# Whitening of 32 images: one Newton step folded into the weights, transposes of 768 columns, and the last pair's stores on SyncE

### What is the reference?

```python
def _L0_conv_ref(x, weight1, bias1):           # x: (32, 256, 48, 48) f32, G = 32
    N, C, H, W = x.shape
    x1 = x.reshape(N, C // G, G, H, W).transpose(0, 2, 1, 3, 4).reshape(N, G, -1)
    mean = x1.mean(-1, keepdims=True)
    xc = x1 - mean
    M = xc.shape[2]
    cov = xc @ xc.transpose(0, 2, 1) / M + EPS * jnp.eye(G, dtype=x.dtype)
    decorr = isqrt_newton_schulz(cov, N_ITER)  # 10 steps: T = 0.5 (3 I - Z Y); Y = Y T; Z = T Z
    y = weight1 @ decorr @ xc + bias1
    return y.reshape(N, G, C // G, H, W).transpose(0, 2, 1, 3, 4).reshape(N, C, H, W)
```

### What was edited?

The step order changes. The last Newton step no longer updates Y and Z: its matrix T and the weight times Z come out of one product of 64 columns, VectorE makes two small matrices of it, and one product per half spreads them. The chain has 21 steps in place of 23. The product for the norm moves from slot 1 to slot 2 of round 0, VectorE's six operations on it from slot 1 to slot 4, and the next product from slot 3 to slot 5; on ScalarE the square root now comes behind the first eviction of the round. The mean goes to the bias by four small matmuls of their own and one VectorE operation at slot 0 of the round after. VectorE transposes 768 columns in slots 0 and 2 of a round in place of 384 in each of four. The last two images are stored through SyncE's queue, in the same parts as before (one for the first, three for the second).

```diff
-FOLD = NEXT_0 + 1 + 2 * (NEWTON - 1)
-SPREAD = FOLD + 1
-STEP_AT = {1: NORM, 3: NEXT_0} | {t + 1: t for t in range(NEXT_0 + 1, SPREAD + 1)}
-assert max(STEP_AT) == ROUNDS * SLOTS_A_ROUND - 1
+LAST = NEXT_0 + 1 + 2 * (NEWTON - 2)
+SPREAD = LAST + 1
+OFFSET_AT, NORM_AT, NORM_OUT_AT, NEXT_0_AT = 0, 2, 4, 5
+PE_AT = {NORM_AT: NORM} | {NEXT_0_AT + t - NEXT_0: t for t in range(NEXT_0, SPREAD + 1)}
+DVE_AT = {NORM_OUT_AT: NORM} | {NEXT_0_AT + t - NEXT_0: t for t in range(NEXT_0, SPREAD + 1)}
+assert max(PE_AT) == ROUNDS * SLOTS_A_ROUND - 1
 
 
 ASIDE = NEXT_0 + 8
-EXTRA = {t: 1 for t in range(ASIDE, ASIDE + 4)} | {NORM: 1}
-OPS = {t: 1 + EXTRA.get(t, 0) for t in range(NORM, SPREAD + 1)} | {GATHER: 4, NORM: 6, SPREAD: 2}
+EXTRA = {t: 1 for t in range(ASIDE, ASIDE + 3)} | {GATHER: 1, NORM: 1}
+OPS = {t: 1 + EXTRA.get(t, 0) for t in range(NORM, SPREAD + 1)} | {GATHER: 5, NORM: 6, LAST: 2}
 OPS_TOTAL = sum(OPS.values())
 STEPS = SPREAD + 1
 
-C_COV, C_REST, C_OUTER = 0, G, G + 4
-C_NORM, C_PRODUCT, C_NEXT, C_SPREAD, C_OFFSET = 0, 0, G, 2 * Q, 0
+C_COV, C_REST, C_MEANS, C_OUTER = 0, G, G + 2, G + 4
+C_NORM, C_PRODUCT, C_NEXT, C_SPREAD, C_OFFSET = 0, 0, Q, 3 * Q, 4 * Q
 YZ = G + Q
...
+        def store(engine, n, pieces, signals):
+
+            engine.wait_ge(y_read, IMAGE_PIECES * n + pieces.stop)
+            cols = slice(STRIP * pieces.start, STRIP * pieces.stop)
+            slot = xs[n % SLOTS]
+            engine.dma_start(out_v[n, :, 0, cols], slot[:, 0, cols]).then_inc(signals[0], 16)
+
+            for rows, channels in ((slice(0, HALF), slice(HALF, P)), (slice(HALF, P), slice(0, HALF))):
+                engine.dma_start(out_v[n, channels, 1, cols], slot[rows, 1, cols]).then_inc(signals[1], 16)
...
+            for n in range(IMAGES):
+                load(n)
+            for n in range(IMAGES - PAIR, IMAGES):
+                for q in range(0, IMAGE_PIECES, IMAGE_PIECES // PARTS[n]):
+                    store(sp, n, slice(q, q + IMAGE_PIECES // PARTS[n]), [stored_last] * 2)
+            sp.wait_ge(stored_last, 16 * 3 * sum(PARTS.values()))
...
-                    act.wait_ge(chain_dve, OPS_TOTAL * (c + 1))
+                    act.wait_ge(offset_dve, c + 1)
...
-                    if j == 1 and exists(c - 1):
+                    if j == 2 and exists(c - 1):
                         half_root(c - 1)
...
+                    if exists(c - 2):
+                        output(c - 2, 2 * j)
                     if j == 0 and exists(c - 1):
                         root(c - 1)
-                    if exists(c - 2):
-                        output(c - 2, 2 * j)
...
-            def transpose(n, k):
-
-                p, q, part = k * QUARTERS // TWELFTHS, k // 2, k % 2
-                if k % (TWELFTHS // QUARTERS) == 0:
-                    dve.wait_ge(centred, QUARTERS * n + p + 1)
-                if part == 0 and n > 0:
+            then(nc.vector.tensor_scalar(eye15_wide[:], eye_col[0:Q, :].unsqueeze(1).to_broadcast([Q, 2, G]), 1.5, None,
+                                         ALU.mult))
+            then(nc.vector.tensor_scalar(mean_mat[:], eye_col[:].unsqueeze(1).to_broadcast([P, 2, G]), 1.0 / SAMPLES,
+                                         None, ALU.mult))
+
+            def transpose(n, q):
+
+                h, at = q // PIECES, PIECE * (q % PIECES)
+
+                dve.wait_ge(centred, QUARTERS * n + (PIECE * (q % PIECES + 1) - 1) // QUARTER + ROW_PARTS * h + 1)
+                if n > 0:
 
                     dve.wait_ge(cov_done, IMAGE_PIECES * (n - 1) + q + 1)
-                h, at = k * TWELFTH // PIXELS, k * TWELFTH % PIXELS
-                nc.vector.transpose(xt[q][:, TILES // 2 * part:TILES // 2 * (part + 1), 0:CH],
-                                    xs[n % SLOTS][:, h, at:at + TWELFTH]).then_inc(transposed, 1)
+                nc.vector.transpose(xt[q][:, :, 0:CH], xs[n % SLOTS][:, h, at:at + PIECE]).then_inc(transposed, 1)
...
+                    link(nc.vector.tensor_copy(means[0:Q, c % 2, :], gather_ps[:, C_MEANS:C_MEANS + PAIR]))
...
-                elif t < FOLD:
-                    first = G if t == FOLD - 1 else 0
-                    link(nc.vector.scalar_tensor_tensor(out=yz[0:Q, first:YZ], in0=yz[0:Q, first:YZ], scalar=1.5,
-                                                        in1=following[:, first:YZ], op0=ALU.mult, op1=ALU.add))
-                elif t == FOLD:
-                    link(nc.vector.tensor_scalar(folded[:], product.unsqueeze(1).to_broadcast([Q, 2, G]),
-                                                 RSQ, None, ALU.mult))
+                elif t < LAST:
+                    link(nc.vector.scalar_tensor_tensor(out=yz[0:Q], in0=yz[0:Q], scalar=1.5, in1=following,
+                                                        op0=ALU.mult, op1=ALU.add))
+                elif t == LAST:
+
+                    weighted, product = product, chain_ps[0:Q, C_PRODUCT + G:C_PRODUCT + 2 * G]
+                    link(nc.vector.scalar_tensor_tensor(
+                        out=t_wide[:], in0=product.unsqueeze(1).to_broadcast([Q, 2, G]), scalar=-0.5, in1=eye15_wide[:],
+                        op0=ALU.mult, op1=ALU.add))
+                    link(nc.vector.scalar_tensor_tensor(
+                        out=folded[:], in0=weighted.unsqueeze(1).to_broadcast([Q, PAIR, G]), scalar=RSQ, in1=own,
+                        op0=ALU.mult, op1=ALU.mult))
...
-                    link(nc.vector.tensor_scalar(y_bias[:, c % 2, :], chain_ps[:, C_OFFSET:C_OFFSET + PAIR], -1.0,
-                                                 b_col[:, 0:1], ALU.mult, ALU.add))
...
+            def offset(c):
+
+                dve.wait_ge(offset_pe, c + 1)
+                nc.vector.tensor_scalar(y_bias[:, c % 2, :], chain_ps[:, C_OFFSET:C_OFFSET + PAIR], -1.0,
+                                        b_col[:, 0:1], ALU.mult, ALU.add).then_inc(offset_dve, 1)
...
-                    if s in STEP_AT and exists(c - 1):
-                        chain(c - 1, STEP_AT[s])
+                    if s == OFFSET_AT and exists(c - 2):
+                        offset(c - 2)
+                    if s in DVE_AT and exists(c - 1):
+                        chain(c - 1, DVE_AT[s])
...
-                        transpose(n, (4 * j + 8) % TWELFTHS + s % SLOTS_A_ROUND)
+                    if n < IMAGES and s % 2 == 0:
+                        transpose(n, (2 * j + 4) % IMAGE_PIECES + s % SLOTS_A_ROUND // 2)
...
-                elif t < FOLD - 1:
+                elif t < LAST:
                     ins = nc.tensor.matmul(chain_ps[0:Q, C_NEXT:C_NEXT + YZ], factor, both, start=True, stop=True)
-                elif t == FOLD - 1:
-                    ins = nc.tensor.matmul(chain_ps[0:Q, C_NEXT + G:C_NEXT + YZ], factor, z, start=True, stop=True)
-                elif t == FOLD:
-                    ins = nc.tensor.matmul(chain_ps[0:Q, C_PRODUCT:C_PRODUCT + G], z, w_t[:], start=True, stop=True)
+                elif t == LAST:
+                    ins = nc.tensor.matmul(chain_ps[0:Q, C_PRODUCT:C_PRODUCT + 2 * G], z, wyz[rows, 0:2 * G],
+                                           start=True, stop=True)
                 else:
                     for half in range(2):
-                        out_rows = slice(HALF * half, HALF * (half + 1))
-                        for i in range(PAIR):
-                            at = C_SPREAD + G * i
-                            nc.tensor.matmul(chain_ps[out_rows, at:at + G], pick[:, i].rearrange("p b g -> p (b g)"),
-                                             folded[:, 0, :], start=True, stop=True)
-                        ins = nc.tensor.matmul(chain_ps[out_rows, C_OFFSET:C_OFFSET + PAIR],
-                                               folded[:].rearrange("p b g -> p (b g)"), d_mask[:],
-                                               start=True, stop=True)
+                        ins = nc.tensor.matmul(chain_ps[HALF * half:HALF * (half + 1), C_SPREAD:C_SPREAD + PAIR * G],
+                                               t_wide[:].rearrange("p k g -> p (k g)"),
+                                               folded[:].rearrange("p i g -> p (i g)"), start=True, stop=True)
                 ins.then_inc(chain_pe, 1)
+
+            def offset(c):
+
+                pe.wait_ge(chain_dve, OPS_TOTAL * (c + 1))
+                for half in range(2):
+                    for i in range(PAIR):
+                        ins = nc.tensor.matmul(chain_ps[HALF * half:HALF * (half + 1), C_OFFSET + i:C_OFFSET + i + 1],
+                                               apply_w[:, c % 2, i].rearrange("p k g -> p (k g)"),
+                                               means[:, c % 2, i:i + 1], start=True, stop=True)
+                ins.then_inc(offset_pe, 1)
```

More of the change, by code:

```diff
@@ L25 @@
 SHIFT_PIXELS = PIXELS // 8
+PARTS = {IMAGES - 2: 1, IMAGES - 1: 3}
 PIECES = 3
@@ L43 @@
 QUARTERS = HALVES * ROW_PARTS
-TWELFTH = PIECE // 2
-TWELFTHS = 2 * IMAGE_PIECES
 BANK = 512
@@ L118, in whiten @@
         col = sb("col", [Q, 9])
```

(48 more changed lines are left out.)

21 lines of the change are left out of this document (11 added, 10 removed).

### What did one profiled run look like?

One profiled execution on the slowest core, in us unless ns is written; L12 is line 12 of the kernel. 1 busy time (PEld: TensorE's weight loads), 2 busy tenths in 40 slices (PEclk: granted clock), 3 DMA queues, 4 the chain that ended last, 5 costly groups with the idle time before them and its releaser, 6 DMA issues.

```text
span 461.0 us, 17013 instructions
## 1 busy us (share of the span) xinstructions
PE 379.3 (82%) x7392; PEld 271.3 (59%) x7392; DVE 329.4 (71%) x1033; ACT 332.9 (72%) x450; POOL 56.8 (12%) x108
## 2 busy tenths in 40 slices
PE   0868899898989899898989897989999897977700
PEld 0856766666657667675756665666767575633100
DVE  5767887797869777988868787779888786643000
ACT  5772478797969868787878787787878796455800
POOL 0000001111111111020111111111102011112500
PEclk9976999999999989999989999899999999999965
DMA  7999939999999999999999999999999666677990
GB/s 271 416 409 410 412 141 284 338 346 351 381 358 404 357 394 344 398 390 390 385 383 362 381 394 382 367 327 388 384 391 388 218 208 208 200 213 225 312 268 18
DMA packets 28747, 152.11 MB, mean 330 GB/s; under 512 B 3968, under 2 KB 3968, under 8 KB 20736
## 3 DMA queue, kind: packets, MB, share of 16 engines
q0 software_dynamic: 9952, 75.50, 46.6%
q1 hardware_dynamic: 18432, 75.51, 43.2%
q10 hardware_dynamic: 288, 0.01, 0.0%
HBM read 75.51 MB, written 75.50 MB: 328 GB/s over the span
## 4 chain that ended last, share of the span: by engine, by line
PE 67%; DVE 11%; ACT 8%; issue 5%; DMA 2%; POOL 1%; SPq 0%; DVEq 0%; POOLq 0%; ACTq 0%
PE cov_ps L432 29%; PE y_ps L493 25%; PE chain_ps L464 6%; ACT image L220 6%; DVE transposed L315 5%; PE chain_ps L462 2%; DMA image<-x 2%; PE cov_ps L444 1%; PE chain_ps L474 1%; POOL y L188 1%; DVE yz L353 1%; DVE t_mat L354 1%; DVE col L350 1%; ACT image L230 1%; PE chain_ps L466 1%
## 5 line engine op out<-in xcount | busy, mean ns | idle before, releaser
L315 DVE STREAM_TRANSPOSE transposed<-image 128x384 f32<-128x384 f32 x384 | 215.7, 572 | 13.5 <-ACT image L220 2.8
L230 ACT ACTIVATE image<-y_ps,y_bias 128x768 f32<-128x768 f32 x192 | 164.8, 894 | 68.4 <-PE y_ps L493 67.7
L432 PE MATMUL cov_ps<-transposed 128*64 128x65 f32 x4608 | 178.7, 231 | 5.4 <-issue 5.4
L493 PE MATMUL y_ps<-image,apply_w 64*64 64x384 f32 x1536 | 171.8, 513 | 4.4 <-issue 2.3
L432 PEld LDWEIGHTS cov_ps<-transposed 128*64 128x64 f32 x4608 | 160.9, 142 | 14.5 <-issue 6.3
L220 ACT ACTIVATE image<-image,shift 128x1152 f32<-128x1152 f32 x128 | 156.1, 1248 | 1.8 <-DMA image<-x 0.8
L493 PEld LDWEIGHTS y_ps<-image,apply_w 64*64 64x64 f32 x1536 | 58.9, 135 | 15.1 <-ACT image L230 7.6
L186 POOL DMA_DIRECT2D y<-image x34 | 19.4, 572 | 381.1 <-ACT image L230 381.1
L462 PEld LDWEIGHTS chain_ps<-yz 128*64 128x64 f32 (+1 forms) x288 | 32.8, 138 | 35.4 <-DVE yz L367 27.3
L367 DVE SCALAR_TENSOR_TENSOR yz<-yz,chain_ps 64x96 f32<-64x96 f32 x144 | 33.8, 234 | 22.9 <-PE chain_ps L464 16.9
L464 PE MATMUL chain_ps<-yz,t_mat 64*64 64x96 f32 x256 | 47.0, 265 | 3.4 <-DVE t_mat L362 3.4
(11 more groups left out here) (59 smaller groups left out, 167.1 us busy)
## 6 DMA issues: line engine op xcount, KB each, us to landing
image<-x SPq DMA_DIRECT2D x128, 576.0 KB, 11.2
y<-image POOLq DMA_DIRECT2D x31, 1152.0 KB, 8.6
y<-image POOLq DMA_DIRECT2D x62, 576.0 KB, 11.0
y<-image POOLq DMA_DIRECT2D x3, 384.0 KB, 12.2
y<-image POOLq DMA_DIRECT2D x6, 192.0 KB, 11.6
b_col<-bias ACTq DMA_DIRECT2D x4, 0.1 KB, 6.3
w_nat<-weight ACTq DMA_DIRECT2D x2, 4.0 KB, 4.3
```

Source lines behind the costliest of these rows:

```text
L230: nc.scalar.activation(xs[n % SLOTS][:, :, STRIP * q:STRIP * (q + 1)], y_ps[:, f % 2, :, 0:STRIP], ACT.Identity, bias=y_bias[:, c % 2, i:i ...
L315: nc.vector.transpose(xt[q][:, TILES // 2 * part:TILES // 2 * (part + 1), 0:CH], xs[n % SLOTS][:, h, at:at + TWELFTH]).then_inc(transposed, 1)
L432: ins = nc.tensor.matmul(cov_ps[rows, n % 2, 0:GRAM], xt[q][:, t, 0:CH], xt[q][:, t, 0:GRAM], start=q == 0 and t < 2, stop=q == IMAGE_PIEC ...
L493: ins = nc.tensor.matmul(y_ps[out_rows, f % 2, h, 0:STRIP], apply_w[rows, c % 2, i].rearrange("p k g -> p (k g)"), xs[n % SLOTS][rows, h, ...
```

### How long did it take before?

| what | value |
|---|---|
| time, median of 3 runs (466.63 to 466.77) | 466.69 us |
| the profiled execution: its own time | 462.93 us |
| its span | 461.0 us |
| busy: TensorE / VectorE / ScalarE / GpSimd | 379.3 / 329.4 / 332.9 / 56.8 us |
| TensorE busy in the stretch 200 to 390 us | 173.35 of 190 us |
| transposes of 128 x 384 (VectorE) | 384, 572 ns each |
| evictions of 128 x 768 / centring of 128 x 1152 (ScalarE) | 192 of 894 ns / 128 of 1248 ns |
| starts of the covariance of rounds 2, 3, 4 and 5 of one pair | 214.23, 217.77, 221.52, 225.06 us |
| last pair's chain without the other stages, squared sums to output weights | 406.09 to 424.46 us |
| GpSimd's issue of the three parts of a store | 0.58 and 1.07 us |
| last store's issue | 437.24 to 438.88 us |

### What happened to the run time?

Run time went down by 5.1%.

The changed kernel takes 443.1 us (median of four runs, 439.54 to 445.4) against 466.73 us for the kernel before; the ratio is 0.9488, with a 95% interval of 0.9392 to 0.9583. On two other chips it came out at 0.9642 (0.9543 to 0.9741) and 0.9669 (0.958 to 0.9758). Times are medians of all runs of a kernel, while ratios and intervals leave out slow runs, those more than 1.5% above the kernel's fastest: where the two disagree, the ratio is the fairer comparison. The profiled executions are 462.93 us before, which is shorter than all four times of this comparison, and 445.4 us after, the longest of four; their spans are 461.0 and 443.6 us. So the two profiles show 17.4 us of the gain of 23.6 us, and the rest lies in how single executions scatter (over 8 to 19 us within one comparison for the kernel before, over 3 to 6 us for the changed one).

The account below looks back on a forecast made before the run. It took the lockstep of TensorE and VectorE through the chain as the bound; 13 us over 15 pairs, 1 us for the last chain and 1 us for stores sum to 15, cut to 10.5: 456 us, range 447 to 467.

Parts of the forecast that it names:

- the last pair's stores: End of the kernel: SyncE's hardware-queue stores spare part of the 1.6 us of the last issue, 1 us.
- The wait for the norm: Round 0: TensorE's 1.66 us wait for the norm's factor shrinks by half as the root moves back, 0.8 us a pair.
- the smaller products: Last products of a pair's chain: being smaller, they save 0.1 us a pair.
- The other rounds hardly gain: Rounds other than 0: half a round needs 1.8 us with 768-column transposes, 3.6 us a round, as three rounds measure before.
- the forecast's deduction: Off the 15 us sum: lockstep of chain and transposes may return a third, leaving 10.5 us.
- The last pair's chain: Behind the last covariance: two steps fewer at 0.7 us each, less 0.6 us for the later norm, give 1 us.
- The strongest case for the other side: Chain-transpose loop: transposes of 1.0 us or more make rounds 3.8 to 3.9 us, about 471 us; slower 0.18.

### Why was the prediction right in its direction and wrong in its size?

The forecast was 456 us, in a range of 447 to 467; the kernel took 443.1 us against 466.7, ratio 0.9488.

**The main cause: the last pair's stores left GpSimd.** The forecast gave these 1 us, as a part of the 1.6 us in which GpSimd issued the last store, and put the time behind the last landing at nothing. This is the step that failed: it is worth 10.4 us of the span. With the stores of the last two images moved to SyncE and nothing else, the kernel before took 457.64 us in place of 469.83 (ratio 0.9732), and from the last eviction to the end of the span 13.6 us in place of 24.1; on another chip the ratio was 0.9826, with an interval that reaches 1, and the end 13.4 us. The changed kernel with these stores given back to GpSimd had an end of 23.6 us again. What costs is an instruction (DRAIN) with which GpSimd closes its program. Before, it took 8.40 us and stood behind the waits for GpSimd's last stores; 8 us of the span show no engine busy and 0 GB/s. In the changed kernel it takes 7.42 us and ends 6.4 us before the last byte of SyncE's stores is written. With a third of the last image given back to GpSimd it took 7.66 us, and 4.3 us of it stood at the end without traffic. The issue and landing themselves gave 1.8 us, near the 1 us forecast; the other 8.6 us lie behind the last byte written. The hint was on the page before: the DMA rate of the last fortieth of the span was 18 GB/s, and the last issue stood 22 us before the end where landing took 11.6. I read the tail as bound by the writes and did not ask what followed them.

The Trainium skill, "DMA: Bandwidth & Descriptors", section "SWDGE vs HWDGE vs iDMA", says that the hardware queues of SyncE and ScalarE are faster to set up than GpSimd's software queue, without a figure for its end. Stores of 192 KB landed in 3.6 us from SyncE in the changed kernel and in 11.6 us from GpSimd in the kernel before, which points the same way, though a landing holds much more than the set-up. The Trainium skill, "VectorE: DVE Perf Modes", section "The DRAIN you can't avoid", gives the DRAIN that stands ahead of and behind a program as a constant of about 12 ns on all engines. This case's records differ for the one behind it: 7.4 to 8.4 us on GpSimd, 0.9 us on TensorE and ScalarE; the measurement decides.

**The wait for the norm: right.** The forecast was that TensorE's wait of 1.66 us for the factor made from the norm would halve, for 0.9 us a pair with the smaller products. It measured 0.89 us, and the part of an undisturbed pair outside the eight loops of chain and transpose fell from 10.07 to 9.22 us. With the old order put back into the changed kernel the undisturbed period rose from 24.01 to 24.52 us, and the ratio to the kernel before from 0.9642 to 0.9819, which is 8 us. What the forecast did not price is what the long wait does to the clock. In six profiles with the old order, 17 of the 19 stretches at 1.2 GHz in the steady part (from 60 us to 55 us before the end) began 1.1 to 2.0 us after a wait of 1.45 to 1.66 us for that factor; in three of the changed kernel none of four did, and each of those followed a wait for instructions of 1.5 us or more. Such a stretch cost the kernel before 1.6 us each time, three times in its profile.

**"The other rounds hardly gain": wrong by an amount that counts.** The forecast took 3.6 us a round before and after, from a loop (half a round: two chain steps and a transpose of 768 columns) of 1.8 us. The loop itself was right to 0.02 us (1.82 measured). What was too high is the other side: the same loops with two transposes of 384 columns took mostly 1.65 to 1.75 us before, while the one loop with two side operations of the chain takes about 2.05 us in both kernels. The eight loops of a pair take 14.79 us in place of 14.22, or 3.70 us a round in place of 3.55. So of the 0.85 us gained outside the loops, 0.57 are lost again, and the undisturbed pair is 0.28 us shorter and not 0.9: 4 us over 15 pairs, where 13 us were summed and about 9 us left after the forecast's deduction. The pairs' 7.1 us in the profiles hold this and fewer disturbed pairs. Transposes of 768 put alone into the kernel before made its pair 0.53 us longer; taken out of the changed kernel they gave 0.8 us a pair and 9 us in all (439.25 against 448.18 us).

**The last pair's chain: right in kind.** The forecast was 1 us less behind the last covariance; from the start of the last pair's Newton steps to the last eviction it measured 27.7 us in place of 29.4. Of the folded last step alone, with the old order and short transposes, no gain can be measured in the time (456.53 against 457.02 us); in an undisturbed pair it is 0.2 to 0.3 us, where 0.1 us was forecast.

So the compute part of the profiled gain is 7 us where 14 us were summed, and the end is 10.4 us where 1 us was summed. Without the end's 1 us the forecast, after its deduction, had 9.5 us for the compute part, not far from 7; it is the end that put the time below the range. The strongest case for the other side, a loop of 3.8 to 3.9 us a round, came half true (3.7) and was outweighed.

**What stays open.** 17.4 us of the 23.6 are seen in the two profiled executions. The rest hangs on how often an execution meets stops of TensorE's instruction supply and stretches at half clock. The shorter wait at the norm is a candidate for some of it, since fewer stretches at 1.2 GHz follow it, but no run isolates that.

### What carries over to other kernels?

Look at the last tens of microseconds by stretch: if the last bytes have moved and the span goes on, ask which engine still closes its queue, and give the last transfers to another queue so that this closing runs under them. Where two engines take turns, fewer and longer instructions need not gain anything, however much busy time they save; here they lost 9 us. Look for a place where the partner's answer is still out, and keep two links of a chain apart by other work. A wait can cost more than its length, if the clock falls behind it. When ScalarE makes a value that two engines wait for, put it ahead of bulk evictions; here one 0.15 us operation placed one eviction too late cost 9 and 13 us on two chips.

### What did the runs show of the hardware?

GpSimd's closing instruction (DRAIN) is 7.4 to 8.4 us long in every kernel here. Its length goes with the number of transfers that GpSimd issued in the whole program: 7.416, 7.661 and 8.396 us after 90, 93 and 102 of them, 0.082 us each. Only three counts were seen, so how far the line reaches is open; a program with fewer, larger stores on GpSimd would test it.

TensorE's clock can drop after a wait in the middle of dense work, not only at the start. In the first profile of the kernel with the root ahead of the eviction and transposes of 384, TensorE waited 2.02 us for instructions until 254.84 us; the granted clock by microsecond from there:

```profile
254.00:255.00 1.00, 0.16 (x4) 0.16 (x6) 0.00 (x0) 0.87 (x1) 0.00 (x0) 1.00 1.02 406
255.00:256.00 1.00, 1.00 (x26) 1.00 (x26) 0.66 (x2) 0.00 (x0) 0.00 (x0) 0.56 1.02 429
256.00:257.00 1.00, 1.00 (x17) 0.88 (x17) 0.14 (x1) 0.00 (x0) 0.00 (x0) 0.50 1.01 424
257.00:258.00 1.00, 1.00 (x9) 0.38 (x2) 0.80 (x2) 0.00 (x0) 0.00 (x0) 0.50 1.03 433
258.00:259.00 1.00, 1.00 (x14) 0.54 (x10) 0.39 (x3) 0.50 (x1) 0.00 (x0) 0.73 1.03 422
```

That is 2.4 GHz until 255, 1.2 GHz to 258.5, and 2.4 GHz again. In this stretch TensorE works at half speed although it is fully busy. In the kernel before, three of the nine waits of 1.66 us at the norm were followed by such a stretch within 2 us, at 161, 236 and 287 us (the first of them below, in the kernel before); the pairs that hold them took 25.88, 25.90 and 25.88 us, where an undisturbed one takes 24.3: 1.6 us each, as much again as the wait. After the other six the clock stayed.

```profile
159.00:161.00 2.00, 1.15 (x26) 0.97 (x26) 1.83 (x8) 2.00 (x4) 0.00 (x0) 1.00 1.03 412
161.00:163.00 2.00, 1.84 (x30) 1.73 (x34) 1.36 (x5) 0.35 (x1) 0.00 (x0) 0.56 1.01 421
```

TensorE also stops for instructions, 8 to 20 times an execution and up to 3.6 us at a time, in every kernel here. These stops fall at other places in each execution, which is part of why one kernel's times scatter. That a kernel with less slack passes more of them on is argued here and not shown.
